# Two images side by side on the partitions in the shares, transposes and value products of a vision block

### Which function is being tuned?

```python
h = concat([zeros, patches(x) @ W + b]) + emb_table[:37]          # 37 tokens, D = 192
# first attention, 12 heads of 16; l = 1: landmarks are the tokens
attn2 = softmax(q_landmarks @ k_landmarks.T)
z = attn2.T / (max(abs(attn2).sum(-1)) * max(abs(attn2).sum(-2)))   # maxima over every image and head
for _ in range(6):
    xz = attn2 @ z
    z = 0.25 * z @ (13 * I - xz @ (15 * I - xz @ (7 * I - xz)))
h = h + proj(attn1 @ (z @ (attn3 @ v)))
# second block
x2 = layernorm(h); a = softmax(q2 @ k2.T / 4); h = h + a @ v2 @ Wo.T + bo
xm = layernorm(h); w, i = top_k(softmax(xm @ Wr + br), 2)
out = h + sum_e combine[e] * (gelu(xm @ w1[e] + b1[e]) @ w2[e] + b2[e])
```

### What was edited?

Two images now share the partitions: one at rows 0 to 37, the other at 64 to 101 (`half_rows`). The own shares `an` are padded to 64 columns an image, so that one transpose of 128 columns turns three heads of both images (`turn_pair`, instead of one transpose for each image); `at`, `vs` and `v2` hold an image in either half, and the value matmuls of two images write one bank in the two halves of TensorE's columns. In the order of TensorE the last column sums M8 stand before U0 and U1, U2 moves behind the spread of the maxima, the Gram matrices are copied by ScalarE instead of VectorE, and C2 is dropped. The row sums of the shares are multiplied once at the end. Amounts of fill change. At the start the first weights come in pieces of 1, 2 and 3 chunks of 128 features instead of 2, 2 and 2, and the bias row is spread by one matmul instead of two and masked on GpSimd.

```diff
 PC = PD // 128
-PIECES = 3
+FIRST_CHUNKS = [0, 1, 3]
+PIECES = len(FIRST_CHUNKS)
 KB = D // 2
...
 WARM_UP = 7
-START_FILL, PIECE_FILL = 4, 1
-FILL = {(0, 3): 2, (1, 3): 2, (0, 9): 8, (1, 9): 2, (0, 10): 1, (1, 10): 2, (1, 12): 3}
-MAX_FILL, SCALE_FILL = 4, 3
+START_FILL = 3
+FILL = {(0, 3): 2, (1, 3): 2, (0, 6): 4, (1, 6): 2, (0, 9): 8, (1, 9): 2, (0, 10): 1, (1, 10): 2, (1, 12): 3}
+MAX_FILL, SCALE_FILL = 1, 2
 GELU_FILL = 0
...
         rowsum = sb("rowsum", [R, UNITS])
-        an = sb("an", [R, OWN, NU, S])
-        vs = sb("vs", [S, OWN, D])
+        an = sb("an", [R, OT, NU, PER, 64])
+        vs = sb("vs", [128, OT, D])
         ubd = sb("ubd", [128, OWN, NP, 2 * DH])
...
+        def half_rows(s, n):
+            return slice(s % PER * 64, s % PER * 64 + n)
...
-        PE_ORDER = ("E0 E1 E2 T0 W4 E3 T1 Q0 T2 E4 T3 S0 Q1 E5 S1 T4 E6 S2 T5 M0 Q2 M1 E7 S3 T6 E8 S4 T7 M2 "
-                    "Q3 M3 E9 S5 T8 S6 T9 M4 Q4 C0 C1 C2 A0 A1 M5 S7 A2 S8 G0 G1 C3 V0 A3 V1 M6 M7 G2 G3 U0 U1 U2 M8").split()
-        DVE_ORDER = ("F0 F1 B0 F2 B1 F3 B2 B3 F4 S0 S1 B4 N0 N1 F5 S2 S3 B5 N2 N3 F6 S4 S5 B6 N4 N5 F7 S6 S7 B7 N6 N7 F8 S8 S9 "
-                     "B8 N8 N9 F9 S10 S11 B9 N10 S12 S13 N11 A0 N12 N13 S14 S15 N14 S16 S17 G0 G1 N15 N16 N17").split()
-        ACT_ORDER = ("T0 T1 Q0 T2 T3 X0 X1 Q1 T4 X2 X3 T5 X4 X5 Q2 T6 X6 X7 T7 X8 X9 Q3 T8 X10 X11 T9 X12 X13 Q4 A0 X14 A1 "
-                     "X15 X16 A2 X17 V0 A3 V1 U0 U1 U2").split()
+        PE_ORDER = ("E0 E1 E2 T0 W2 T1 E3 Q0 T2 E4 T3 S0 Q1 E5 S1 T4 E6 S2 T5 M0 Q2 M1 E7 S3 T6 E8 S4 T7 M2 "
+                    "Q3 M3 E9 S5 T8 S6 T9 M4 Q4 C0 C1 A0 M5 S7 A1 S8 G0 G1 C3 V0 V1 M6 M7 G2 G3 M8 U0 U1").split()
+        DVE_ORDER = ("F0 B0 F1 B1 F2 F3 B2 B3 F4 S0 S1 B4 N0 N1 F5 S2 S3 B5 N2 N3 F6 S4 S5 B6 N4 N5 F7 S6 S7 B7 N6 N7 F8 S8 S9 "
+                     "B8 N8 N9 F9 S10 S11 B9 N10 S12 S13 N11 A0 N12 N13 S14 S15 N14 S16 S17 N15 N16 N17").split()
+        ACT_ORDER = ("T0 T1 Q0 T2 T3 X0 X1 Q1 T4 X2 X3 T5 X4 X5 Q2 T6 X6 X7 T7 X8 X9 Q3 T8 X10 X11 T9 X12 X13 Q4 A0 X14 "
+                     "X15 A1 X16 X17 G0 G1 V0 V1 G2 G3 U0 U1").split()
...
             for piece in range(PIECES):
-                ks = slice(piece * PC // PIECES, (piece + 1) * PC // PIECES)
+                ks = slice(FIRST_CHUNKS[piece], (FIRST_CHUNKS + [PC])[piece + 1])
                 sp.dma_start(first_in[:, ks, :], first[:, ks, :]).then_inc(tok_in[piece], 16)
             sp.dma_start(pt_own[:, :, :], pat_own).then_inc(patches_in[1], 16)
-            sp.dma_start(posb[0:OR, 0, :], pos_own).then_inc(pos_in[0], 16)
+            sp.dma_start(own_pos[:, :], pos_own).then_inc(pos_in[0], 16)
             for t in range(XT):
                 sp.dma_start(pt_oth[:, t, :, :], pat_oth[t]).then_inc(patches_in[OT + t], 16)
                 if t == 0:
                     sp.dma_start(cst[:, 0:EARLY_COLS], consts_early).then_inc(consts_in, 16)
-                    sp.dma_start(posb[:, 1:3, :], pos_oth).then_inc(pos_in[1], 16)
+                    sp.dma_start(posb[:, 1, :], pos_oth[0]).then_inc(pos_in[1], 16)
+                if t == 1:
+                    sp.dma_start(posb[:, 2, :], pos_oth[1]).then_inc(pos_in[2], 16)
                 if t == 2:
...
             keep_busy(cs_bank, START_FILL)
-            pe.wait_ge(row_in, 16)
-            mm(bank[2][:, 0:D], brow[:, D:D + 128], brow[:, 0:D], start=True, stop=True)
-            mm(bank[2][:, D:2 * D], brow[:, D + 128:D + 256], brow[:, 0:D], start=True, stop=True).then_inc(btok_ps, 1)
+            def spread_bias():
+                pe.wait_ge(row_in, 16)
+                mm(bank[2][:, 0:D], brow[:, D:D + 128], brow[:, 0:D], start=True, stop=True).then_inc(btok_ps, 1)
...
                 for k in range(PC):
-                    if i == 0 and k % (PC // PIECES) == 0:
-                        if k > 0:
-                            keep_busy(cs_bank, PIECE_FILL)
-                        pe.wait_ge(tok_in[k // (PC // PIECES)], 16)
+                    if i == 0 and k in FIRST_CHUNKS:
+                        if FIRST_CHUNKS.index(k) == 1:
+                            spread_bias()
+                        pe.wait_ge(tok_in[FIRST_CHUNKS.index(k)], 16)
                     src = (first_in[:, k, D:D + OR], pt_own[:, k, :])[i] if i < OT else pt_oth[:, i - OT, k, :]
...
                     pe.wait_ge(h_done, TILES)
-                if s == 2:
-                    pe.wait_ge(xt_sb, TILES)
                 if s == 3:
                     pe.wait_ge(qk_sb, QK_PIECES * len(CHUNKS))
                 clear(inv_bank[s])
-            def own_at(s):
+            def turn_pair(dst, t, m):
+                for i in range(NU):
+                    last = tr(dst[0:m, i * R:(i + 1) * R], an[:, t, i, :, :].rearrange("p s n -> p (s n)")[:, 0:m], R)
+                return last
+            def own_at(t):
                 pe.wait_ge(an_done, 2)
-                if s >= 2:
-                    pe.wait_ge(at_sb, s if s == OWN - 1 else 1)
-                for t in range(NU):
-                    last = tr(at_bank[s][0:S, t * R:(t + 1) * R], an[:, s, t, :], R)
-                last.then_inc(at_ps, 1)
-            def own_v(half):
-                if half == 0:
+                pe.wait_ge(an_zero, 1)
+                if t == 0:
+                    pe.wait_ge(xt_sb, TILES)
+                if t > 0:
+                    pe.wait_ge(at_sb, t)
+                turn_pair(tr_bank, t, 128).then_inc(at_ps, 1)
+            def own_v(t):
+                if t == 0:
                     pe.wait_ge(attn1_in, ATTN1_IN)
-                for i in range(PER):
-                    s = half * PER + i
-                    dst = qk_bank[half][0:S, i * D:(i + 1) * D]
-                    tok = slice(s * S, (s + 1) * S)
-                    mm(dst, xt[:, 0, tok], wv[0][0][:, :], start=True, stop=False)
-                    last = mm(dst, xt[:, 1, tok], wv[0][1][:, :], start=False, stop=True)
+                for k in range(2):
+                    for s in images_of(t):
+                        last = mm(qk_bank[t][half_rows(s, S), 0:D], xt[:, k, s * S:(s + 1) * S], wv[0][k][:, :],
+                                  start=(k == 0), stop=(k == 1))
                 last.then_inc(v_ps, 1)
             def own_gram(s):
-                pe.wait_ge(at_sb, s + 1)
+                pe.wait_ge(at_sb, s // PER + 1)
                 if s >= 2:
                     pe.wait_ge(gram_sb, s - 1)
                 for h in range(H):
                     p, rows = h // 2, slice(h % 2 * 64, h % 2 * 64 + S)
-                    last = mm(emb_bank[s % 2][rows, p * S:(p + 1) * S], at[:, s, h, :], at[:, s, h, :], start=True, stop=True)
+                    last = mm(emb_bank[s % 2][rows, p * S:(p + 1) * S], at[half_rows(s, S), s // PER, h, :],
+                              at[half_rows(s, S), s // PER, h, :], start=True, stop=True)
                 last.then_inc(gram_ps, 1)
...
                     p, rows = h // 2, slice(h % 2 * 64, h % 2 * 64 + S)
-                    last = mm(u_bank[s][rows, p * DH:(p + 1) * DH], at[:, s, h, :], vs[:, s, h * DH:(h + 1) * DH],
+                    last = mm(u_bank[s][rows, p * DH:(p + 1) * DH], at[half_rows(s, S), s // PER, h, :],
+                              vs[half_rows(s, S), s // PER, h * DH:(h + 1) * DH],
                               start=True, stop=True)
...
-            own_u(OWN - 1)
+            own_u(2)
+            own_u(3)
...
-            def values2(t, i):
-                tok = slice((t * PER + i) * S, (t * PER + i + 1) * S)
-                dst = chain_bank[t][1][0:S, i * D:(i + 1) * D]
-                mm(dst, x2[0][:, tok], wv[1][0][:, :], start=True, stop=False)
-                mm(dst, x2[1][:, tok], wv[1][1][:, :], start=False, stop=True).then_inc(v2_ps[t], 1)
+            def values2(t):
+                for k in range(2):
+                    for s in images_of(t):
+                        last = mm(chain_bank[t][1][half_rows(s, S), 0:D], x2[k][:, s * S:(s + 1) * S], wv[1][k][:, :],
+                                  start=(k == 0), stop=(k == 1))
+                last.then_inc(v2_ps[t], 1)
...
                     if t == OT - 1:
-                        for i in range(OT * PER):
-                            values2(i // PER, i % PER)
+                        for i in range(OT):
+                            values2(i)
                 if k == 6:
-                    for s in images:
-                        pe.wait_ge(an2_done, s + 1)
-                        for i in range(NU):
-                            last = tr(at2_bank(t, s)[0:TOK, i * R:(i + 1) * R], an[:, s, i, 0:TOK], R)
-                        last.then_inc(at2_ps, 1)
+                    pe.wait_ge(an2_done, PER * (t + 1))
+                    turn_pair(C[0], t, PAIR_ROWS).then_inc(at2_ps, 1)
                 if k == 7:
                     pe.wait_ge(v2_sb, t + 1)
-                    for ready in at2_sb:
-                        pe.wait_ge(ready, t + 1)
+                    pe.wait_ge(at2_sb, t + 1)
```

(108 more changed lines are left out.)

### What did one profiled run look like?

One profiled execution on the slowest core, in us unless ns is written; L12 is line 12 of the kernel. 1 busy time (PEld: TensorE's weight loads), 2 busy tenths in 40 slices (PEclk: granted clock), 3 DMA queues, 4 the chain that ended last, 5 costly groups with the idle time before them and its releaser, 6 DMA issues. The chain is left out here.

```text
span 179.0 us, 6401 instructions; the slowest of 8 cores (177.1 to 179.0 us)
## 1 busy us (share of the span) xinstructions
PE 171.2 (96%) x2734; PEld 152.9 (85%) x2734; DVE 96.7 (54%) x337; ACT 74.3 (42%) x204; POOL 52.0 (29%) x100
## 2 busy tenths in 40 slices
PE   7998999999999999999999999999999999999992
PEld 6898899879877977779999997968898999999981
DVE  0044285966949959746665556694663633333321
ACT  2101746374293654331444432837454444333321
POOL 8152143341422222505555554500570000000000
PEclk9999999999999999965999999999999999999999
DMA  6999989994000000000000006996000000000000
GB/s 150 276 275 343 240 190 334 330 322 168 0 2 4 0 0 4 4 4 4 0 0 0 4 0 202 328 279 253 0 0 5 0 5 0 4 0 4 0 4 25
DMA packets 7390, 16.83 MB, mean 94 GB/s; under 512 B 1649, under 2 KB 3274, under 8 KB 7370
## 3 DMA queue, kind: packets, MB, share of 16 engines
q1 hardware_dynamic: 7252, 16.49, 30.4%
q10 hardware_dynamic: 118, 0.06, 0.1%
HBM read 16.43 MB, written 0.11 MB: 92 GB/s over the span
## 5 line engine op out<-in xcount | busy, mean ns | idle before, releaser
L993 ACT ACTIVATE ht_sb<-ps,b1t_sb 128x148 f32<-128x148 f32 x48 | 15.8, 381 | 21.9 <-PE ps L814 18.8
L1242 DVE TENSOR_TENSOR ht_sb<-ht_sb,cb_sb 128x148 f32<-128x148 f32 x48 | 13.4, 312 | 20.0 <-ACT ht_sb L993 19.7
L814 PE MATMUL ps<-xm_sb,w1t_sb 64*128 64x148 f32 x288 | 20.7, 292 | 0.1
L814 PEld LDWEIGHTS ps<-xm_sb,w1t_sb 64*128 64x128 f32 x288 | 18.7, 187 | 1.7 <-issue 1.4
L830 PE MATMUL ps<-ht_sb,w2t_sb 128*64 128x148 f32 x288 | 19.9, 291 | 0.0
L1310 POOL TENSOR_TENSOR v_sb<-x_sb,cst_sb 128x228 f32<-128x228 f32 x24 | 14.5, 635 | 15.8 <-PE ps L664 15.7
L830 PEld LDWEIGHTS ps<-ht_sb,w2t_sb 128*64 128x64 f32 x288 | 17.9, 137 | 0.9 <-issue 0.9
L1273 POOL TENSOR_TENSOR ex_sb<-ex_sb,rz_sb 114x304 f32<-114x304 f32 (+1 forms) x18 | 11.5, 640 | 23.7 <-DVE rz_sb L1062 23.7
L526 PE MATMUL ps<-first_in_sb,pt_oth_sb 128*126 128x192 f32 x96 | 17.1, 328 | 0.0
L526 PEld LDWEIGHTS ps<-first_in_sb,pt_oth_sb 128*126 128x126 f32 x96 | 15.5, 188 | 1.0 <-issue 0.9
L858 ACT ACTIVATE x_sb<-ps 128x228 f32<-128x228 f32 x24 | 8.7, 361 | 17.2 <-PE ps L664 16.6
(11 more groups left out here) (173 smaller groups left out, 284.9 us busy)
## 6 DMA issues: line engine op xcount, KB each, us to landing
w1t_sb<-w SPq DMA_DIRECT2D x8, 576.0 KB, 10.1
w2t_sb<-w SPq DMA_DIRECT2D x8, 576.0 KB, 6.7
pt_oth_sb<-pat_oth SPq DMA_DIRECT2D x8, 378.0 KB, 9.5
first_in_sb<-first SPq DMA_DIRECT2D x3, 268.0 KB, 3.9
wqk_sb<-wqk SPq DMA_DIRECT2D x4, 192.0 KB, 7.1
pickt_sb<-pick SPq DMA_DIRECT2D x1, 512.0 KB
wv_sb<-wv SPq DMA_DIRECT2D x4, 72.0 KB
wproj_sb<-wproj SPq DMA_DIRECT2D x1, 288.0 KB
```

The lines of the kernel that those rows point to most:

```text
L814: last = mm(h_bank[hidden_bank(j + i)][:, 0:MC], w1t[rows, e, f // 2, c, :], xm[rows, c, :], start=(c == 0), stop=(c == KC - 1))
L993: nc.scalar.activation(ht[:, j % RING, :], h_bank[hidden_bank(j)][:, 0:MC], ACT.Gelu, bias=b1t[:, e, f:f + 1])\
L1242: VE.tensor_tensor(ht[:, j % RING, :], ht[:, j % RING, :], cb[:, j // FC, :], ALU.mult).then_inc(hc_done, 1)
```

### What were the times without the change?

| what | value |
|---|---|
| device time, median (and each run) | 181.74 us (203.82, 181.74, 181.47) |
| profiled execution | 180.82 us, span 179.0 us on core 2; cores 177.1 to 179.0 us |
| busy on that core | PE 171.2, PEld 152.9, DVE 96.7, ACT 74.3, POOL 52.0 us |
| 0 to 10 us: PE busy, clock | 8.81 us, 1.00 |
| 62 to 77 us | 14.90 us, 1.00 |
| 77 to 82 us | 5.00 us, 0.54 |
| 82 to 106 us (inverse) | 23.78 us, 0.95 |
| 118 to 126 us (second attention) | 7.82 us, 1.00 |

### Faster or slower?

Change in run time: -2.7%.

The changed kernel takes 176.22 us (median of 4 runs, 175.56 to 177.38) against 181.61 us before; one of the four executions before, of 203.82 us, fell in a slower state of the chip, and over the others the ratio is 0.973, with a 95% interval of 0.969 to 0.977. The profiled execution of the changed kernel took 175.56 us, its cores 172.1 to 173.7 us. The slowest is core 1.

The account below looks back on a forecast made before the run. The prediction took TensorE to bound the kernel from the first embedding matmul to the first inverse product. Its terms, 4.1 - 0.3 + 0.5 + 0.4 = 4.7 us, led from 181.7 to 177.0 us, 175.3 to 179.3 in 8 cases of 10.

Parts of the forecast that it names:

- work taken from TensorE between the clearing matmuls and the last column sums: Ahead of the inverse: savings in value matmuls, transposes, a clearing matmul and value products, together 4.1 us, less 0.3 for waiting.
- The value matmuls: First attention, ahead of the inverse: eight products cost some 2.7 us without overlaps; in column halves about 1.35 go.
- the transposes: First attention, ahead of the inverse: of sixteen transposes eight stay, saving 1.0 us.
- the clearing matmul: Ahead of the inverse: one clearing matmul goes, saving about 0.4 us.
- three products by values: Ahead of the last sums: about 1.4 us of products now hide in the chain before the first square, replacing fill.
- a new wait for the last softmax: At the last sums: they should wait little, as the softmax chain gets shorter too; 0.3 us taken off.
- Two column halves of TensorE at once: Value products of two images should overlap, as the expert down products do in turn to the two column halves.
- The start: Kernel start: smaller fills and one broadcast product less give 0.5 us, partly eaten by waits.
- The second attention: Values lose about 1.2 us and transposes 0.9, but VectorE's softmax sets the pace and fill is added: 0.4 us saved.
- a clock at half speed on all cores: Strongest way to miss: less fill lowers all clocks into the inverse, some 3 us, ending near 180; no separate chance given.

### Why was the prediction right in its sum, and wrong in several of its terms?

The prediction was 177.0 us with 175.3 to 179.3, and 176.22 was measured; it expected 4.7 us less, and 5.4 were measured.

- **Main cause, as forecast: work taken from TensorE between the clearing matmuls and the last column sums.** The forecast was 4.1 us less a wait of 0.3; this stretch went from 14.63 to 10.62 us on every core, 4.01 less. The value matmuls gave 1.34 us (forecast 1.35), the transposes 0.89 (1.0), the clearing matmul 0.39 (0.4), three products by values that no longer stand ahead of the sums 1.40 (1.4), and a new wait for the last softmax took 0.24 back (0.3). These are readings of the two timelines. Put back one at a time, the parts are worth less there: 1.10 us for the values in one half of the columns, 0.78 for the order, and 0.39 for eight more transposes, four of which only filled a wait that was there. Each run swallowed some wait for another engine, so the 4.01 us are the worth of the parts together.
- **Two column halves of TensorE at once: shown.** With the values of both images written to the same half of the columns, and all else of TensorE's work kept, the eight matmuls took 2.8 us instead of 1.5 and the stretch grew by 1.10 us, a bit less than their own time, since the wait for the softmax went. Running them image by image, with only the order changed, cost nothing (1.53 us). So the engine works in both halves even when two matmuls of the same half follow each other. In the Trainium skill, "TensorEngine Tiling (Array Packing)", section Key Properties, tiles operate independently, and different ones can load weights and multiply in parallel; by that rule, this case's trace agrees, with 2.8 us against 1.5.
- **The value of the new order was overstated.** The prediction counted 1.4 us for the three products that hide in the chain after the last sums. With the order alone put back, the stretch to the last sums grew by 0.78 us, but the chain to the spread matmul shrank by 0.20 and the first turn of the inverse by 0.41: the change had moved the copy of another product onto VectorE just ahead of the first operation that TensorE waits for. From the clearing matmuls to the second turn of the inverse the order is worth 0.19 us, not 1.4; most of the gain was given back in two places behind the stretch that I had looked at. The kernel with the order alone put back took 175.88 us, no more than the changed one.
- **The start was wrong.** The prediction counted 0.5 us less from one broadcast fewer and less fill; the clearing matmuls came at 62.24 us against 62.20. With the old pieces, fills and order of the start put back and only the single broadcast and its masking kept, the first queries came at 17.15 us instead of 17.99, and the kernel took 174.74 us; 0.8 of the 1.5 us gained stands in the start, and the rest in no stage of the profiles. So the single broadcast (with what goes with it) gives 0.73 us against the 17.88 of before, as medians of one execution each, and the rest of the new start costs 0.84: with the second transpose moved ahead of the fourth tile's embedding, TensorE waits up to 1.6 us for VectorE, and up to 1.4 us for the third piece of weights, which is larger now. Which of the two weighs more was not separated.
- **A gain that the prediction did not have: the first turn of the inverse,** 5.04 to 4.36 us. Before the change TensorE stood still for 0.33 to 1.02 us in the middle of it on seven cores that ran at full clock, waiting for nothing that the profile names, shortly after a 16 KB load of instructions. The changed program has some 60 instructions fewer ahead of the loop, and the gap is gone; with 60 instructions added at the very start it was back, and the turn took 4.97 us. Core 2, whose clock was low there before the change, had no such gap, as if the slower engine did not outrun what it waits for. In both programs 1723 records of TensorE and its weight loads stand ahead of the gap, on every core that has it, and it comes only in the first of six passes over the same code. So it belongs to a place in the program and goes when the program ahead of it is shorter; one run shows this, and that run also began 4.35 us later. That TensorE waits for the fetch of the next block of the program is the reading that fits, and it is not shown: the changed kernel has a 16 KB load in this turn too, on all eight cores, without a gap. In the Trainium skill, "Runtime: NRT & Kernel Launch", section Instruction fetch mechanics, the program comes in blocks of 16 KiB or 256 instructions, and crossing into the next is said to be mostly hidden; the trace agrees on the size of the loads, and if the reading holds, up to 1.02 us were not hidden here.
- **The second attention** gave 0.54 us for 0.4 forecast, of about 2.1 us of work taken away, as VectorE's softmax sets the pace there: on core 0 its last division for the first two images ends at 113.58 us, and their transposes start at 113.69.
- **The clock fell on single cores only.** The way in which the time could have ended near 180 us was a clock at half speed on all cores behind less fill. The low clock before, 0.54 from 77 to 82 us, was that of one core, which took 25.0 us from the clearing matmuls to the second turn of the inverse where the others took 23.2. In the profiled execution of the changed kernel no core's clock fell there. With the value matmuls reordered image by image it fell on three cores around the first squares, to 0.50, which is the lower of its two levels (1.2 of 2.4 GHz), at 0.9 us each (19.6 instead of 18.7). In the other executions of the changed kernel, which have no profile, single cores had means down to 0.975, and those of 176.87 and 177.38 us ended on such cores. At the start the clock fell to 0.57 from 8 to 12 us on one core of the profiled execution, behind a wait of 1.39 us for weights.

The sum came out close because errors cancelled: the start (+0.5) and the order's returns (+0.6) against the first turn's vanished gap (about 1.1 us: the turn took 3.95 us without gap and without the second copy). The stages gained 4.9 us and the kernel 5.4; before the change the slowest core of the profiled execution was the one with the low clock, which the medians of the stages leave out. How much of the 0.5 us that makes was not separated.

### What carries over to other kernels?

When work leaves the engine that bounds a stretch, read what it waits for right behind the stretch too: two of the moved pieces here came back as a later start of another engine's first operation. Small products over few columns of the array went in both column halves at once, in either of the two orders tried, so pairing them side by side was worth half their time, 1.3 of 2.7 us. Try each part of a bundle alone: with the old start put back this one took 174.74 us instead of 176.22.

### What did the runs show of the hardware that was not expected?

- Fifteen matmuls of two columns on 128x128 weights took 6.40 us (30 records at 0.21 us) from 3.4 us on, hardly less each than the fill of 128 columns just ahead of them (6 records in 1.49 us, 0.25 each). Short matmuls with full weights are no cheap way to pass time or to add instructions.
- The number of instructions ahead of a loop decided whether its first turn had a gap of up to 1.02 us, always behind the same 1723 records; a 16 KB load of instructions stood near it both with the gap and without.
- The granted clock fell to 0.50 on three of eight cores while TensorE was busy: 2.00 of the 2.00 us from 76 to 78 us on core 0, and 3.90 of 4 us in the stretch from 70 to 74 us ahead of it. It cost each core 0.9 us; the longer fall before the change left its core 1.8 us behind the others.
- Two matmuls that share a half did not keep the other half from working: 1.53 us by image, 1.50 alternating, 2.8 in one half.
